# Local-attention stage: its first loads issued ahead of the cleared places, the clearing moved to GpSimd, and the first norms reordered

### What does this kernel compute?

```python
x = x + L0_xattn(ctx_768, layernorm(x), mask, ...)
x = x + L0_ffn(layernorm(x), ...)            # mixture of experts
x = x + L1_xattn(layernorm(x), ctx_768, ...)
x = x + L1_ffn(layernorm(x), ...)            # the local stage

def _layer(x, wqkv, qs, ksc, wo, lg, lb, w1, b1, w2, b2):   # twice
    h = shift_token(x)                       # second half of the columns comes from the token before
    q, k, v = split(h @ wqkv)                # 8 heads of 64
    q = l2norm(q) * qs; k = l2norm(k) * ksc
    q, k = rotary_xpos(q, k)
    x = x + local_attention(q, k, v) @ wo    # a window sees itself and the one before
    h = layernorm(shift_token(x)) * lg + lb
    a, g = split(h @ w1 + b1)
    return x + (a * gelu(g)) @ w2 + b2
```

### What was edited?

SP issues its first loads without waiting for `setup`; it waits for it only ahead of `load_b(0)`, the loads of w1 and w2. The third part of wqkv is issued behind the second pair of x instead of behind the fourth. DVE clears only one column of XTA; POOL clears the other five places, two behind the first pair's deviations, three behind the first tile's inverse norms. POOL takes the deviations of pairs 1 to 3 ahead of the first tile's inverse norms. PE and ACT wait for `setup` at 4, and PE for 9 only ahead of the common loop. DVE normalizes pairs 1 and 2 ahead of the first tile's squares and pair 3 ahead of the scaling of the first tile's keys. PE and ACT turn and keep pair 2 (of 0 to 3) ahead of the second tile's queries and keys.

```diff
--- before.py
+++ after.py
@@ -1990,7 +1990,6 @@
         with nc.Block() as block:
             @block.sync
             def _(sp):
-                sp.wait_ge(setup, 9)
                 for q in (xr_loaded, xs_loaded, a_loaded, b_loaded, *h_loaded, stored):
                     q.start(sp)
 
@@ -2021,14 +2020,16 @@
                 sp.dma_start(gains[:], w["lgains"][0].partition_broadcast(P)).then_inc(first_gains, 16)
                 sp.dma_start(wqkv[:, :, 0:2 * INNER], w["wqkv"][0, :, :, 0:2 * INNER]).then_inc(first_w, 16)
                 sp.dma_start(turns[:, 0, :, :], w["turns"][:, 0, :, :]).then_inc(first_gains, 16)
-                for j in range(1, 4):
-                    load_first(j)
+                load_first(1)
                 sp.dma_start(wqkv[:, :, 2 * INNER:3 * INNER], w["wqkv"][0, :, :, 2 * INNER:3 * INNER]).then_inc(a_loaded.sem, 16)
+                load_first(2)
+                load_first(3)
                 sp.dma_start(mask[:], w["lmask"]).then_inc(consts, 16)
                 sp.dma_start(turns[:, 1:N, :, :], w["turns"][:, 1:N, :, :]).then_inc(consts, 16)
                 sp.dma_start(wo[:], w["wo"][0]).then_inc(a_loaded.sem, 16)
                 sp.sem_inc(a_loaded.sem, 16)
                 sp.sem_inc(xs_loaded.sem, 16)
+                sp.wait_ge(setup, 9)
                 load_b(0)
                 for layer in range(DEPTH):
                     for t in range(2):
@@ -2073,7 +2074,6 @@
                 gp.memset(mhalf[:], -0.5).then_inc(setup, 1)
                 gp.memset(eps[:], EPS).then_inc(setup, 1)
                 gp.memset(ones[:], 1.0).then_inc(setup, 1)
-                gp.wait_ge(setup, 9)
                 def inverse_deviations(k):
 
                     gp.wait_ge(stats.sem, stats.now(k, 0))
@@ -2088,7 +2088,10 @@
                     gp.wait_ge(first_sums, j + 1)
                     gp.tensor_tensor(rs[:, 1, pair], rs[:, 0, pair], mhalf[:, 0:2], ALU.pow).then_inc(first_rstd, 1)
 
+                gp.wait_ge(setup, 3)
                 first_deviations(0)
+                gp.memset(KT[:, :, 0, :], 0.0).then_inc(setup, 1)
+                gp.memset(V[:, 0, :], 0.0).then_inc(setup, 1)
                 gp.sem_inc(pool_sum, 1)
                 gp.sem_inc(rs_ready.sem, 1)
 
@@ -2097,9 +2100,12 @@
                     gp.wait_ge(ss_ready.sem, ss_ready.now(i, n))
                     gp.tensor_tensor(rn[:, n % 2, :, :].rearrange("p h a -> p (h a)"), ssm[:], mhalf[:], ALU.pow).then_inc(rn_ready.sem, 1)
 
-                inverse_norms(0, 0)
                 for j in range(1, 4):
                     first_deviations(j)
+                inverse_norms(0, 0)
+                gp.memset(w1_last[:, :, REST:GATE_AT], 0.0).then_inc(setup, 1)
+                gp.memset(U_last[:], 0.0).then_inc(setup, 1)
+                gp.memset(w2[:, WIDE, :], 0.0).then_inc(setup, 1)
                 inverse_norms(0, 1)
 
                 def layer(i, then):
@@ -2141,7 +2147,7 @@
                 for q in (xa_turned, x2_turned, qk_done, v_done, q_turned, k_turned, scored, ep_turned, eo_turned, av_done,
                           y_done, x1_turned, g_done, a_done, w2_done):
                     q.start(pe)
-                pe.wait_ge(setup, 9)
+                pe.wait_ge(setup, 4)
 
                 def turn_pair(src, first_tile, done):
 
@@ -2330,12 +2336,13 @@
                 values(0)
                 at(v_kept, 0)
                 turn_xs(0, 1)
+                turn_xs(0, 2)
                 query_key(1, 0)
                 query_key(1, 1)
                 turn_q(0)
                 turn_k(0)
-                turn_xs(0, 2)
                 turn_xs(0, 3)
+                pe.wait_ge(setup, 9)
                 for b in range(BATCH):
                     for l in range(DEPTH):
                         i = b * DEPTH + l
@@ -2441,7 +2448,7 @@
             def _(a):
                 for q in (xa_kept, x2_kept, sq_done, v_kept, qt_ready, kt_ready, exp_done, ep_kept, eo_kept, r_kept, hn_ready, ge_ready):
                     q.start(a)
-                a.wait_ge(setup, 9)
+                a.wait_ge(setup, 4)
 
                 def keep_turned(dst, tiles, first_tile, ready, bank=VB):
                     w = tiles * P
@@ -2516,10 +2523,10 @@
                 squares(0)
                 keep_v(0)
                 keep_xs(0, 1)
+                keep_xs(0, 2)
                 squares(1)
                 keep_q(0)
                 keep_k(0)
-                keep_xs(0, 2)
                 keep_xs(0, 3)
                 for b in range(BATCH):
                     for l in range(DEPTH):
@@ -2585,13 +2592,7 @@
                 for q in (stats, xa_ready, qk_read, ss_ready, q_ready, k_ready, nm_ready, rden_ready, ot_ready, x1_ready,
                           h_stats, h_normed, u_ready, x2_ready):
                     q.start(v)
-                v.memset(KT[:, :, 0, :], 0.0).then_inc(setup, 1)
-                v.memset(V[:, 0, :], 0.0).then_inc(setup, 1)
                 v.memset(XTA[:, :, 0:1], 0.0).then_inc(setup, 1)
-                v.memset(w1_last[:, :, REST:GATE_AT], 0.0).then_inc(setup, 1)
-                v.memset(U_last[:], 0.0).then_inc(setup, 1)
-                v.memset(w2[:, WIDE, :], 0.0).then_inc(setup, 1)
-                v.wait_ge(setup, 9)
                 def x_stats(k):
 
                     for n in range(N):
@@ -2651,6 +2652,9 @@
                 v.wait_ge(first_gains, 32)
                 v.tensor_tensor(RT[:, 0, :, :], turns[:, 0, :, :], gains[:], ALU.mult).then_inc(first_turns, 1)
                 first_moments(1)
+                first_moments(2)
+                first_norm(1)
+                first_norm(2)
 
                 def first_squares(n):
                     v.wait_ge(sq_done.sem, sq_done.now(0, n))
@@ -2666,9 +2670,8 @@
                 rotate(0)
                 v.wait_ge(qk_read.sem, qk_read.now(0, 0))
                 v.tensor_tensor(RQ[:], M1[:], M2[:], ALU.add).then_inc(q_ready.sem, 1)
-                first_norm(1)
-                first_moments(2)
                 first_moments(3)
+                first_norm(3)
                 v.wait_ge(q_ready.sem, q_ready.now(0, 0))
                 v.wait_ge(rn_ready.sem, rn_ready.now(0, 0))
                 scaled_k(0)
@@ -2677,8 +2680,6 @@
                 v.tensor_scalar(mask[:], mask[:], -1.0, None, ALU.mult).then_inc(mask_turned, 1)
                 v.wait_ge(mask_turned, 1)
                 v.tensor_tensor(RT[:, 1:N, :, :], turns[:, 1:N, :, :], gains[:].unsqueeze(1).to_broadcast([P, N - 1, 4, HDL]), ALU.mult).then_inc(first_turns, 1)
-                first_norm(2)
-                first_norm(3)
                 v.wait_ge(first_turns, 2)
                 rotate(1)
                 for b in range(BATCH):
```

### Where does the old version spend its time?

One profiled execution on the slowest core, in us unless ns is written; L12 is line 12 of the kernel. 1 busy time (PEld: TensorE's weight loads), 2 busy tenths in 40 slices (PEclk: granted clock), 3 DMA queues, 4 the chain that ended last, 5 costly groups with the idle time before them and its releaser, 6 DMA issues. The chain is left out here.

```text
span 3052.4 us, 52391 instructions
## 1 busy us (share of the span) xinstructions
PE 2902.0 (95%) x18140; PEld 1912.7 (63%) x18141; DVE 1750.9 (57%) x4996; ACT 1471.0 (48%) x4052; POOL 703.6 (23%) x896
## 2 busy tenths in 40 slices
PE   8979999996999997999969999999999999999997
PEld 4547777774656654777746666565666656566664
DVE  5546666664222224777757465673756647475664
ACT  5546666663111113666636456363644636364562
POOL 5511112211000003333213122230322213132221
PEclk9989999997999998999989999999999999999999
DMA  4473323231000002111030111201111020111102
GB/s 131 125 255 81 102 57 105 61 119 34 23 21 24 21 15 59 34 41 42 19 100 20 52 35 32 68 10 49 37 46 54 16 72 10 42 58 52 33 12 75
DMA packets 154213, 170.98 MB, mean 56 GB/s; under 512 B 34081, under 2 KB 142933, under 8 KB 149749
## 3 DMA queue, kind: packets, MB, share of 16 engines
q1 hardware_dynamic: 149173, 149.38, 16.7%
q0 software_dynamic: 4800, 18.49, 1.8%
HBM read 104.72 MB, written 54.71 MB: 52 GB/s over the span
## 5 line engine op out<-in xcount | busy, mean ns | idle before, releaser
L2098 POOL TENSOR_TENSOR s_rn<-s_ssm,s_mhalf 128x16 f32<-128x16 f32 x66 | 191.6, 2903 | 381.8 <-DVE s_ssm L2630 381.8
L2722 DVE CUSTOM_DVE_ANT_0 s_SBE<-s_SC,s_mask,s_rn 128x256 f32<-128x256 f32 (+1 forms) x512 | 208.0, 461 | 119.5 <-ACT s_SBE L2482 81.3
L1688 ACT ACTIVATE s_E<-s_SC,s_mn 128x154 f32<-128x154 f32 x512 | 194.5, 392 | 141.0 <-DVE s_mn L1735 141.0
L1246 PE MATMUL s_A<-gate_up,s_XT 128*128 x560 | 254.7, 598 | 2.9 <-ACT s_XT L1299 2.9
L2482 ACT ACTIVATE s_SBE<-s_SBE,s_nm 128x256 f32<-128x256 f32 (+1 forms) x512 | 247.4, 492 | 16.0 <-DVE s_nm L2722 16.0
L2169 PE MATMUL s_QK<-s_wqkv,s_XTA 128*128 128x512 f32 x528 | 251.6, 605 | 1.5 <-DMA s_wqkv<-in_wqkv 1.5
L943 ACT ACTIVATE s_E<-s_E,s_pm 128x1178 f32<-128x1178 f32 x128 | 162.4, 1270 | 46.3 <-DVE s_pm L1069 46.3
L1305 ACT ACTIVATE s_SG<-s_A 128x512 f32<-128x512 f32 x70 | 41.8, 597 | 296.2 <-PE s_A L1246 296.1
L838 PE MATMUL s_T<-ident,s_E 128*128 128x128 f32 (+1 forms) x1280 | 178.3, 278 | 1.5 <-ACT s_E L943 1.1
L1316 DVE COPY s_HT<-s_T 128x512 f32<-128x512 f32 x70 | 48.4, 692 | 222.8 <-PE s_T L1261 222.8
L2297 PE MATMUL s_QK<-s_HN,s_w 128*128 128x512 f32 x384 | 175.9, 594 | 0.3
(11 more groups left out here) (321 smaller groups left out, 6447.6 us busy)
## 6 DMA issues: line engine op xcount, KB each, us to landing
scratch_regions<-s_zero SPq DMA_DIRECT2D x32, 516.0 KB, 6.0
s_w<-in_w SPq DMA_DIRECT2D x9, 1368.0 KB
s_wqkv<-in_wqkv SPq DMA_DIRECT2D x8, 1536.0 KB, 7.3
s_X<-in_x SPq DMA_DIRECT2D x64, 128.0 KB, 2.7
gate_up<-in_gate_up SPq DMA_DIRECT2D x8, 1024.0 KB, 19.1
scratch_x<-s_X SPq DMA_DIRECT2D x64, 128.0 KB, 2.1
s_wo<-in_wo SPq DMA_DIRECT2D x9, 512.0 KB, 7.4
s_X<-scratch_regions SPq DMA_DIRECT2D x35, 129.0 KB, 2.1
```

Source lines behind the costliest of these rows:

```text
L1246: ins = pe.matmul(A[u % 2][:, n, :], XT[:, s % 2, k, :], GU[:, bass.ds(groups[s], 1), (e * DC + k) * 2 + n, :].rearrange("p a n -> p (a n) ...
L1688: a.activation(E[:, g % 2, k, i * NCTX:(i + 1) * NCTX], SC[g % 2][:, k, i * NCTX:(i + 1) * NCTX], ACT.Exp, scale=-1.0, bias=mn[:, g % 2, 2 ...
L2098: gp.tensor_tensor(rn[:, n % 2, :, :].rearrange("p h a -> p (h a)"), ssm[:], mhalf[:], ALU.pow).then_inc(rn_ready.sem, 1)
L2722: ins = v.tensor_tensor_reduce(SM[:, g % 2, h, skip:], SC[:, h % 2 * 512 + h // 2 * 2 * P + skip:h % 2 * 512 + (h // 2 + 1) * 2 * P], mask ...
```

### What were the times without the change?

| | before |
|---|---|
| median of 3 runs | 3051.93 us (3048.6 to 3052.45) |
| the profiled execution, its own time | 3054.24 us |
| its span | 3052.4 us |
| mean granted TensorE clock | 0.979 |
| PE busy | 2902.0 us, 95% |
| DVE busy | 1750.9 us, 57% |
| ACT busy | 1471.0 us, 48% |
| POOL busy | 703.6 us, 23% |
| 1565 to 1569 us: PE busy | 0.00 us |
| 1569 to 1577.9 us: PE busy, clock, DMA | 1.09 us, 0.50, 231 GB/s |
| 1577.9 to 1586 us: PE busy, clock, DMA | 5.77 us, 0.75, 413 GB/s |
| 1586 to 1592 us: PE busy, clock, DMA | 2.52 us, 1.00, 216 GB/s |
| 1592 to 1607 us: PE busy, clock, DMA | 9.43 us, 0.74, 15 GB/s |
| 1607 to 1640 us: PE busy, clock, DMA | 32.64 us, 0.96, 37 GB/s |

### What happened to the run time?

About level: a run takes 0.19% less time than it did.

| | before | after |
|---|---|---|
| median | 3051.95 us (22 runs) | 3046.67 us (22 runs, 3042.9 to 3048.72) |
| ratio after to before | | 0.9981, 95% interval 0.9975 to 0.9987 |
| the profiled execution, its own time | 3054.24 us | 3042.96 us |
| its span, mean granted clock | 3052.4 us, 0.979 | 3041.2 us, 0.982 |
| POOL's first constant of the stage | 1566.03 us | 1562.12 us |

What follows compares the result with a forecast made beforehand. The prediction saw no engine full in the stage's first 41 us, bound by load issue, DMA, then a chain through all engines. Terms 4.3 + 1.4 + 1.3 = 7.0 us gave 3045.0 us, range 3040.5 to 3049.5.

Steps and rivals of the forecast that it cites:

- The loads leave 3.2 us earlier: Start of the local stage: SP issues its first load at about 1566.3 instead of 1569.47, moving every first load by 3.2 us.
- The second tile's queries and keys start 4.3 us earlier: On PE in the local stage's opening: start at 1587.6 instead of 1591.89, 4.3 us earlier, the loads' 3.2 us included.
- The norms leave the chain (1.4 us): Ahead of the first masked scores: the last norms, 1.38 us on DVE, leave the chain, counted as 1.4 us.
- the scores no longer wait for PE (1.3 us): At the first masked scores: their 1.32 us wait for PE, which was turning the last pairs, goes away, counted as 1.3 us.
- POOL's late inverse norms could cost up to 1 us: First tile's inverse norms on POOL: done at 1591.5, just ahead of need at 1592.3; a slip costs up to 1 us.
- SP's later loads of w and of the biases could make the kernel slower: SP's loads end near 1626, first shifted copy wanted about 1626.5; if clearing is 10 us slower than assumed, about 3056 us.

### Why was the prediction nearly right, and where it missed?

The main cause of the measured gain is a shorter opening of the local stage: counted from POOL's first constant, the first masked scores come at 31.5 us instead of 41.0, and the first shifted copy (SP's first into `s_H`) 9.0, 6.0 and 8.0 us earlier in three traces of the changed kernel. Two parts make it. With the loads issued early and the clearing on POOL, but the old orders, the first copy comes 3.9 us earlier (3.91 and 3.87 in two traces); with the new orders alone, the loads held and DVE clearing as before, 5.9 and 4.7 us. From there on PE is full (31.87 of the 32.2 us behind 1593.8), and the gain stays: it is 9.03 to 9.08 us through six of eight passes in the first trace. The prediction added up 4.3 us from earlier loads and a shorter wait for the second pair, 1.4 from norms taken off the chain and 1.3 from scores that need not wait for PE, and said 7.0 us and 3045.0 us; the medians say 5.3 us and 3046.67 us on the first chip and 7.5 us on another, with intervals of 4 to 7.6 and 4 to 10 us.

- **The loads leave 3.2 us earlier.** It was 3.40 us. But the values of the first tile, which end the wait for loads, came 4.0, 2.7 and 3.0 us earlier in three traces: the start that wo's landing allows varied by 1.35 us, which the prediction took for fixed.
- **The second tile's queries and keys start 4.3 us earlier.** They started 5.4, 4.0 and 4.3 us earlier. This held; the steps between, values, copy and two turned pairs, took 4.61 us in each trace, against 4.8 forecast.
- **They last as long as before.** This was not said but is in the sum: the change in their length was put at nothing without a reason. It is the step that failed. They took 3.60 us instead of 5.30 in every trace of the changed kernel, since TensorE ran at 2.4 GHz all through them, and mostly at 1.2 GHz before, behind 3.5 us of idle time. In the kernel before with eight more matmuls in that idle time they also took 3.60 us, and its scores came 1.2 us earlier; with the loads issued early and the old orders they took 5.14 and 5.21 us, with the new orders alone 3.60. The orders bring it, and the missing term is 1.7 us.
- **The norms leave the chain (1.4 us), and the scores no longer wait for PE (1.3 us).** From the start of the second tile's sums of squares to the scores it is 8.76 us before and 6.19 after: 2.57 us, against 2.7 forecast. This held.
- **POOL's late inverse norms could cost up to 1 us.** The forecast had them done just ahead of their need. They were not: in the trace after, DVE stood idle for 2.21 us until they came. Most of that was hidden behind PE's queries and keys, and DVE took the second tile's squares 0.17, 1.07 and 0.02 us after they were ready. It is what caps the gain: with the third of the four pairs turned behind the second tile's queries and keys again, PE was 1.8 us earlier and the scores no earlier at all (31.60 us), for DVE stood 2.0 us behind POOL. A new limit in the place of the old one. The change made it itself, by the order on POOL.
- **SP's later loads of w and of the biases could make the kernel slower.** They did not; SP was done with the bias loads 5.9 us ahead of the first copy. The forecast gave POOL's last three clearings 2.0 us and they took 0.9, and it took over the 31.9 us that SP needed before from the first w load to the last bias, which were 27.2 after.

What stood behind the late inverse norms is in POOL's timeline after:

```profile
1582.90 0.20 POOL L2087 TENSOR_TENSOR s_rs<-s_mv,s_eps 128x2 f32<-128x2 f32 x1 [7.52 <-DVE s_mv L2619]
...
1583.83 2.91 POOL L2101 TENSOR_TENSOR s_rn<-s_ssm,s_mhalf 128x16 f32<-128x16 f32 x1
```

POOL sat idle for 7.52 us and waited for the moments of the last pair, while the sums for the inverse norms had been ready since 1578.3. With the inverse norms first they would be done about 5.4 us earlier, an estimate from these two rows and the 2.9 us that they take. DVE's take of the squares could gain by it no more than the 0.02 to 1.07 us above; no kernel here tries it with the other new orders kept.

That 7.0 us came out so near is in part luck. With the clock's 1.7 us the same sum is 8.7, and the opening of the first trace follows it step by step: 5.35 at the start of the second tile, 1.70 by the clock and 2.57 behind its squares, less 0.13 behind POOL and 0.46 between the scores and the first copy, make 9.03. That last stretch took 26.56 us before and 27.02, 27.81 and 27.08 after: with the new orders PE is idle for 3.5 to 4.4 us ahead of the third tile, and its first matmuls run at the low clock. The rest of what kept the medians at 5.3 us is known in part only. One loss lies late in the stage. Between the shifted copies at 2615.7 and 2706.9 us of the trace before, the changed kernel's lead fell from 9.08 to 7.38 us. The table by stretches of the kernel after shows the place, and that of the kernel before shows the same work:

```profile
2667.00:2677.00 10.00, 8.53 (x38) 4.25 (x36) 4.89 (x22) 5.26 (x20) 1.52 (x1) 0.83 0.73 230
```

```profile
2680.00:2690.00 10.00, 8.53 (x54) 4.75 (x51) 5.80 (x28) 5.87 (x20) 1.52 (x1) 1.00 0.71 221
```

PE is idle for 1.5 us at this point in both traces, and the clock fell to 0.83 of full speed on average in one only. The two other traces of the changed kernel have no such step. The kernel with the orders alone has one of 1.7 us there in one of two traces, and the one with the early issue alone has one at another boundary in one of two. So it comes and goes from run to run and does not belong to the change. The Trainium skill ("TensorE: Matmul & The Clock Gate", section "What's actually happening") says that the clock gate's window runs free and does not restart with the kernel, so that the same kernel meets it at another phase in each run. The traces agree in that the step came in three of eleven; where a window lay they do not show.

The orders' 4.7 and 5.9 us differ by the landing of the loads. Counted from the start of the first tile's values, the scores come 5.59 us earlier in both traces: 1.32 from the start of the second tile, 1.70 from the clock and 2.57 behind the squares. What stays open is how much of the clock's share an average run keeps. It showed in all traces, but in both kernels before with matmuls added the low clock was met sooner, by the first tile's values, ahead of the added work (3.59 and 3.62 instead of 1.98 us). And the start of the stage lay between 1561.6 and 1566.0 us of the span in eleven traces, by code that is the same in all. Part of that is the granted clock between 1196 and 1204 us of the span: 0.93 to 1.00 in the six traces with early loads, 0.57 to 0.79 in the three of the kernel before and its variants, and 0.90 and 0.59 in the two with the orders alone. Those two are one kernel, so the kernel alone does not decide it; whether the change makes the higher clock more frequent is not shown. Medians of kernels apart by 2 us do not resolve the single parts.

### What carries over to other kernels?

Where a stage opens with latencies and no engine is full, count from an instruction of its own start, not from the start of the span: that shows microseconds that the medians hardly resolve. Moving a wait earlier is worth its length only as far as the next chain of nearly the same length; look which engine in program order stands behind it (here DVE behind POOL's inverse norms) before moving anything else. When idle time ahead of a group of matmuls goes away, price the group again at the higher clock.

### What did the runs show of the hardware that was not expected?

Clearing on POOL delays DVE. The two normalizations of the first pair took 0.73 us before and 1.36 us in every trace with POOL's clearing beside them, 0.63 us more on the path to the first matmul. The two of before and the two of after, by source line (shortest, median and longest in ns), and POOL's timeline after:

```profile
L2608 DVE TENSOR_SCALAR s_XS<-s_XS,s_mv,s_rs x2: 406/409/412, 1574.4 to 1574.7; 128x256 f32<-128x256 f32 x2
```

```profile
L2609 DVE TENSOR_SCALAR s_XS<-s_XS,s_mv,s_rs x2: 395/720/1045, 1567.1 to 1568.0; 128x256 f32<-128x256 f32 x2
```

```profile
1566.96 0.53 POOL L2093 MEMSET s_KT<- 128x512 f32 x1
1567.42 0.53 POOL L2094 MEMSET s_V<- 128x512 f32 x1
```

With the orders alone, where DVE clears, the same two took 0.73 us. The Trainium skill ("SBUF — State Buffer", section "Who interferes with whom") says that GpSimd shares one pair of ports with VectorE, that a tensor_scalar can claim this pair, and that whoever comes first blocks the other for a whole instruction. The trace agrees in who waits: the first clearing began 0.09 us ahead of the first normalization, and this one took 1.05 us instead of 0.41, while the clearings kept their 0.53 us. The second, which began at 1568.02 behind both clearings, took 0.40 us. The first lost 0.64 us, a little more than one clearing; whether it stood behind one or both is not shown.

The landing of identical transfers varied. The first tile's values, which waited for wo, started 15.90, 17.25 and 16.97 us behind POOL's first constant in three traces of the changed kernel, though the first load left 0.04 us behind it in all; wo itself was issued at 6.34, 6.80 and 6.81. The first tile's queries and keys, which need their weights, started at 8.35, 9.30 and 9.02 us. In the first of these they waited for ACT's copy and not for the weights, so there the 0.63 us of POOL's clearing counted.
